# Weight-scale and ternarize passes reordered, their loads issued from another engine's stream, and two normalizations moved to VectorE in a layer of linear attention and ternary feed-forward

### What is the reference?

```python
def layernorm(x, eps=1e-5): return (x - mean(x)) / sqrt(var(x) + eps)      # over the last axis

def attn(x, Wq, Wk, Wv, Wo):
    q = x @ Wq.T;  k = x @ Wk.T;  v = x @ Wv.T
    kvt = jnp.cumsum(k * v, axis=-2) * (sqrt(2048) / 4096)
    return (q * kvt) @ Wo.T

def ternarize_weights(w):
    gamma = jnp.mean(jnp.abs(w))
    return jnp.sign(jnp.round(w / (gamma + EPS))) * gamma

def bitlinear(x, w):                       # absmax quantization of x: 128 levels
    xn = layer_norm(x)                     # eps 1e-6
    return absmax_quant(xn) @ ternarize_weights(w).T

x = x + attn(layernorm(x), Wq, Wk, Wv, Wo)                                  # x: [8, 4096, 2048] f32
y = layernorm(x)
x = x + bitlinear(gelu(bitlinear(y, w_fc)), w_proj)    # w_fc [8192, 2048], w_proj [2048, 8192]
```

### What does the change do?

- Both gamma passes are emitted right behind phase A of tile 0, ahead of phase B, and their chunk loads are issued by ScalarE instead of SyncE.
- Both ternarize passes are emitted behind D2. That of w_fc stays on ScalarE, its loads issued by ScalarE, columns in the outer loop; that of w_proj is two comparisons and a subtraction on VectorE, its loads issued by SyncE, and gives -1, 0, +1, so its gamma isn't halved.
- Loads of ternary weights in E and F wait for the stores of their own group instead of for all.
- Phase A takes statistics of all four blocks first, with one square root, reciprocal and product for the four, and normalizes on VectorE; D2 normalizes on VectorE.

```diff
--- before.py
+++ after.py
@@ -263,7 +263,7 @@
         def p0eng(j):
             return "ve"
 
-        def phase0_gamma(w_in, nrows, ncols, thg, tag):
+        def phase0_gamma(w_in, nrows, ncols, thg, tag, half_gamma=True):
             nchunk_c = ncols // 2048
             nchunks = (nrows // 128) * nchunk_c
             assert nchunks <= 64
@@ -271,7 +271,7 @@
             for j in range(nchunks):
                 r, c = divmod(j, nchunk_c)
                 sl = j % 2
-                ti = dma("sp", s_p0i[sl], p0in(sl),
+                ti = dma("act", s_p0i[sl], p0in(sl),
                          wr_src[r, :, c * 2048:(c + 1) * 2048],
                          wr=[(tag + "p0i", sl)] + p0in_hkeys(sl))
                 emit("act", lambda e, _s=sl, _j=j: e.activation(
@@ -302,8 +302,8 @@
             t3 = emit("ve", lambda e: e.tensor_single_scalar(
                 gtmp[0:1, 1:2], gtmp[0:1, 0:1], -1.0, ALU.mult),
                 rd=[("gtmp0",)], wr=[("gtmp1",)], deps=[t2])
-            t4 = emit("ve", lambda e: e.tensor_single_scalar(
-                gtmp[0:1, 3:4], gtmp[0:1, 2:3], 0.5, ALU.mult),
+            t4 = emit("ve", lambda e, _s=(0.5 if half_gamma else 1.0): e.tensor_single_scalar(
+                gtmp[0:1, 3:4], gtmp[0:1, 2:3], _s, ALU.mult),
                 rd=[("gtmp2",)], wr=[("gtmp3",)], deps=[t1])
             td5 = dma("sp", s_gf, g2_dram, gtmp[0:1, 0:4],
                       rd=[("gtmp0",), ("gtmp1",), ("gtmp2",), ("gtmp3",)],
@@ -311,34 +311,45 @@
             dma("sp", s_gf, thg[:, 0:4], g2_dram[0:1, :].partition_broadcast(128),
                 rd=[("g2dram",)], wr=[(tag + "thg",)], deps=[td5])
 
-        def phase0_tern(w_in, nrows, ncols, thg, tag, outdst):
-            nchunk_c = ncols // 2048
-            nchunks = (nrows // 128) * nchunk_c
+        def phase0_tern(w_in, nrows, ncols, thg, tag, outdst, order, eng, outkey):
             wr_src = w_in.rearrange("(r p) c -> r p c", p=128)
             t_thg = bd.lastw[(tag + "thg",)]
-            for j in range(nchunks):
-                r, c = divmod(j, nchunk_c)
+            for j, (r, c, grp) in enumerate(order):
                 sl = j % 2
                 oa, ob = 2 * sl, 2 * sl + 1
-                eng = p0eng(j)
-                ti = dma("sp", s_p0i[sl], p0in(sl),
+                ti = dma("act" if eng == "act" else "sp", s_p0i[sl], p0in(sl),
                          wr_src[r, :, c * 2048:(c + 1) * 2048],
                          wr=[(tag + "p0i", sl)] + p0in_hkeys(sl))
-                tA = emit("act", lambda e, _s=sl, _o=oa, _t=thg: e.activation(
-                    p0out(_o), p0in(_s), AF.Sign, bias=_t[:, 1:2]),
-                    rd=[(tag + "p0i", sl), (tag + "thg",)] + p0in_hkeys(sl),
-                    wr=[("p0o", oa)] + p0out_hkeys(oa), deps=[ti, t_thg])
-                tB = emit("act", lambda e, _s=sl, _o=ob, _t=thg: e.activation(
-                    p0out(_o), p0in(_s), AF.Sign, bias=_t[:, 0:1]),
-                    rd=[(tag + "p0i", sl)] + p0in_hkeys(sl),
-                    wr=[("p0o", ob)] + p0out_hkeys(ob), deps=[ti])
-                tC = emit("ve", lambda e, _o=oa: e.tensor_tensor(
-                    p0out(_o), p0out(_o), p0out(_o + 1), ALU.add),
-                    rd=[("p0o", ob)] + p0out_hkeys(ob),
-                    wr=[("p0o", oa)] + p0out_hkeys(oa), deps=[tA, tB])
+                if eng == "act":
+                    tA = emit("act", lambda e, _s=sl, _o=oa, _t=thg: e.activation(
+                        p0out(_o), p0in(_s), AF.Sign, bias=_t[:, 1:2]),
+                        rd=[(tag + "p0i", sl), (tag + "thg",)] + p0in_hkeys(sl),
+                        wr=[("p0o", oa)] + p0out_hkeys(oa), deps=[ti, t_thg])
+                    tB = emit("act", lambda e, _s=sl, _o=ob, _t=thg: e.activation(
+                        p0out(_o), p0in(_s), AF.Sign, bias=_t[:, 0:1]),
+                        rd=[(tag + "p0i", sl)] + p0in_hkeys(sl),
+                        wr=[("p0o", ob)] + p0out_hkeys(ob), deps=[ti])
+                    tC = emit("ve", lambda e, _o=oa: e.tensor_tensor(
+                        p0out(_o), p0out(_o), p0out(_o + 1), ALU.add),
+                        rd=[("p0o", ob)] + p0out_hkeys(ob),
+                        wr=[("p0o", oa)] + p0out_hkeys(oa), deps=[tA, tB])
+                else:
+                    tA = emit("ve", lambda e, _s=sl, _o=oa, _t=thg: e.tensor_single_scalar(
+                        p0out(_o), p0in(_s), _t[:, 0:1], ALU.is_ge),
+                        rd=[(tag + "p0i", sl), (tag + "thg",)] + p0in_hkeys(sl),
+                        wr=[("p0o", oa)] + p0out_hkeys(oa), deps=[ti, t_thg])
+                    tB = emit("ve", lambda e, _s=sl, _o=ob, _t=thg: e.tensor_single_scalar(
+                        p0out(_o), p0in(_s), _t[:, 1:2], ALU.is_le),
+                        rd=[(tag + "p0i", sl)] + p0in_hkeys(sl),
+                        wr=[("p0o", ob)] + p0out_hkeys(ob), deps=[ti])
+                    tC = emit("ve", lambda e, _o=oa: e.tensor_tensor(
+                        p0out(_o), p0out(_o), p0out(_o + 1), ALU.subtract),
+                        rd=[("p0o", ob)] + p0out_hkeys(ob),
+                        wr=[("p0o", oa)] + p0out_hkeys(oa), deps=[tA, tB])
                 dst, src_re = outdst(r, c, p0out(oa))
                 dma("pool", s_p0o[sl], dst, src_re,
-                    rd=[("p0o", oa)] + p0out_hkeys(oa), deps=[tC])
+                    rd=[("p0o", oa)] + p0out_hkeys(oa),
+                    wr=[(outkey, grp)], deps=[tC])
 
         def fc_outdst(r, c, srcap):
             dst = wfc_b4[4 * c:4 * c + 4, :, r * 512:(r + 1) * 512]
@@ -405,36 +416,37 @@
             return toks
 
         def phase_A(i, t_xin):
-            t_xnT = {}
             for b in range(NBA):
-                pb = 0
                 for c in range(4):
                     emit("ve", lambda e, _b=b, _c=c, _i=i: e.bn_stats(
                         stA[:, _b * 24 + _c * 6:_b * 24 + (_c + 1) * 6],
                         xsl(_i, _b, _c)),
                         rd=[("x", b, c)], wr=[("stA", b, c)], deps=[t_xin[b]])
-                t_mv = emit("ve", lambda e, _b=b: e.bn_aggr(
+                emit("ve", lambda e, _b=b: e.bn_aggr(
                     mv1[:, 2 * _b:2 * _b + 2], stA[:, _b * 24:(_b + 1) * 24]),
                     rd=[("stA", b, cc) for cc in range(4)], wr=[("mv1", b)])
-                t_sq = emit("act", lambda e, _b=b: e.activation(
-                    r1[:, _b:_b + 1], mv1[:, 2 * _b + 1:2 * _b + 2], AF.Sqrt,
-                    bias=np.float32(1e-5)),
-                    rd=[("mv1", b)], wr=[("r1", b)], deps=[t_mv])
-                t_r = emit("ve", lambda e, _b=b: e.reciprocal(
-                    r1[:, _b:_b + 1], r1[:, _b:_b + 1]), wr=[("r1", b)], deps=[t_sq])
-                t_nm = emit("ve", lambda e, _b=b: e.tensor_scalar(
-                    nm1[:, _b:_b + 1], mv1[:, 2 * _b:2 * _b + 1], r1[:, _b:_b + 1],
-                    -1.0, ALU.mult, ALU.mult),
-                    rd=[("mv1", b), ("r1", b)], wr=[("nm1", b)], deps=[t_r])
-                t_xn = emit("act", lambda e, _b=b, _pb=pb, _i=i: e.activation(
-                    xn[:, _pb * D:(_pb + 1) * D], xsl(_i, _b), AF.Identity,
-                    bias=nm1[:, _b:_b + 1], scale=r1[:, _b:_b + 1]),
+            t_sq = emit("act", lambda e: e.activation(
+                r1[:, 0:NBA], mv1[:, 1:2 * NBA:2], AF.Sqrt, bias=np.float32(1e-5)),
+                rd=[("mv1", bb) for bb in range(NBA)],
+                wr=[("r1", bb) for bb in range(NBA)])
+            t_r = emit("ve", lambda e: e.reciprocal(r1[:, 0:NBA], r1[:, 0:NBA]),
+                       wr=[("r1", bb) for bb in range(NBA)], deps=[t_sq])
+            t_nm = emit("ve", lambda e: e.scalar_tensor_tensor(
+                nm1[:, 0:NBA], mv1[:, 0:2 * NBA:2], -1.0, r1[:, 0:NBA],
+                ALU.mult, ALU.mult),
+                rd=[("mv1", bb) for bb in range(NBA)] + [("r1", bb) for bb in range(NBA)],
+                wr=[("nm1", bb) for bb in range(NBA)], deps=[t_r])
+            t_xnT = {}
+            for b in range(NBA):
+                t_xn = emit("ve", lambda e, _b=b, _i=i: e.tensor_scalar(
+                    xn[:, 0:D], xsl(_i, _b), r1[:, _b:_b + 1], nm1[:, _b:_b + 1],
+                    ALU.mult, ALU.add),
                     rd=[("r1", b), ("nm1", b)] + [("x", b, ee) for ee in range(NED)],
-                    wr=[("xa", pb)], deps=[t_nm, t_xin[b]])
+                    wr=[("xa", 0)], deps=[t_nm, t_xin[b]])
                 t_xnT.update({(b, hh): tk for hh, tk in transpose_block(
-                    lambda _d, _pb=pb: xn[:, _pb * D + _d * 128:_pb * D + (_d + 1) * 128],
+                    lambda _d: xn[:, _d * 128:(_d + 1) * 128],
                     lambda _h, _b=b: xnT[:, _b * D + _h * 1024:_b * D + (_h + 1) * 1024],
-                    [("xa", pb)], lambda _h, _b=b: [("xT", _b, _h)],
+                    [("xa", 0)], lambda _h, _b=b: [("xT", _b, _h)],
                     [t_xn]).items()})
             return t_xnT
 
```

(26 more changed lines are left out.)

### What does the profiler show before the change?

The page is one execution under the profiler, slowest core; times in us unless marked ns, Lnnn a source line. Parts: engine busy times, 40 slices in busy tenths (PEclk is TensorE's granted clock), DMA queues, the critical chain, the costliest instruction groups (busy, mean ns, idle before and its releaser), DMA issues.

```text
span 9051.9 us, 76912 instructions; the slowest of 8 cores (8923.0 to 9051.9 us)
## 1 busy us (share of the span) xinstructions
PE 6165.6 (68%) x28928; PEld 2871.2 (32%) x28928; DVE 1667.6 (18%) x2539; ACT 1256.7 (14%) x1217; POOL 252.4 (3%) x436
## 2 busy tenths in 40 slices
PE   3710000087797869787977888788877888789787
PEld 1300000033343334333433334333433343334333
DVE  1102202111122022201221122112211121112201
ACT  0055655500001000100010001000000000000100
POOL 0001100000000000000000000000000000000000
PEclk9855555589898989898988899889988998778898
DMA  9887776756543743475446544555455535553474
GB/s 162 165 278 200 200 270 222 239 218 248 195 149 153 284 180 129 166 272 187 146 177 232 195 168 185 196 195 186 161 181 211 200 140 194 204 201 115 159 275 171
DMA packets 234371, 1766.92 MB, mean 195 GB/s; under 512 B 20887, under 2 KB 86552, under 8 KB 94744
## 3 DMA queue, kind: packets, MB, share of 16 engines
q1 hardware_dynamic: 98074, 973.42, 30.9%
q0 software_dynamic: 117504, 654.34, 21.6%
q10 hardware_dynamic: 18432, 134.23, 4.3%
HBM read 1443.08 MB, written 117.51 MB: 172 GB/s over the span
## 4 chain that ended last, share of the span: by engine, by line
PE 56%; DMA 26%; DVE 7%; issue 6%; ACT 5%; DVEq 0%; ACTq 0%; SPq 0%; POOLq 0%; POOL 0%
PE pa L626 20%; PE pa L459 13%; DMA wpj<-wpj_b 10%; PE pa L727 6%; PE pa L560 4%; PE pt L727 3%; PE pc L727 3%; PE pt L701 3%; DMA wpj_b<-h 2%; DMA h<-wfct 2%; DMA h<-wpjt 2%; DMA wfc_b<-h 2%; DMA wat<-wfc_b 2%; ACT h L277 1%; ACT h L331 1%
## 5 line engine op out<-in xcount | busy, mean ns | idle before, releaser
L626 PE MATMUL pa<-wat,xnT 128*128 128x512 bf16 x8192 | 1815.7, 386 | 861.5 <-DMA wat<-wfc_b 861.5
L459 PE MATMUL pa<-wat,xnT 128*128 128x512 bf16 x6144 | 1384.0, 390 | 144.5 <-DMA wat<-wk_b 50.1
L626 PEld LDWEIGHTS pa<-wat,xnT 128*128 128x128 bf16 x8192 | 811.9, 99 | 1862.3 <-issue 952.5
L727 PE MATMUL pa<-wpj,qv 128*128 128x512 bf16 x4096 | 1092.8, 391 | 209.5 <-DMA wpj<-wpj_b 208.7
L459 PEld LDWEIGHTS pa<-wat,xnT 128*128 128x128 bf16 x6144 | 613.7, 100 | 912.9 <-issue 291.7
L373 PE MATMUL pt<-cid,xn 128*128 128x128 bf16 x1024 | 119.4, 310 | 1130.0 <-ACT xn L602 842.7
L644 DVE BATCH_NORM_STATS2 stH<-h 128x6 f32<-128x512 bf16 x512 | 331.1, 686 | 1754.1 <-ACT h L636 1754.1
L727 PEld LDWEIGHTS pa<-wpj,qv 128*128 128x128 bf16 x4096 | 397.2, 100 | 760.1 <-issue 368.6
L727 PE MATMUL pc<-wpj,kv 128*128 128x512 bf16 x2048 | 628.7, 389 | 0.0
L727 PE MATMUL pt<-wpj,kv 128*128 128x512 bf16 x2048 | 627.9, 389 | 0.0
L701 PE MATMUL pt<-cid,h 128*128 128x128 bf16 x2048 | 256.5, 307 | 506.9 <-DVE qv L710 307.7
(11 more groups left out here) (68 smaller groups left out, 2609.5 us busy)
## 6 DMA issues: line engine op xcount, KB each, us to landing
wat<-wfc_b POOLq DMA_DIRECT2D x256, 2048.0 KB, 7.5
wpj<-wpj_b SPq DMA_DIRECT2D x256, 2048.0 KB, 8.5
h<-wfct SPq DMA_DIRECT2D x128, 1024.0 KB, 5.4
h<-wpjt SPq DMA_DIRECT2D x128, 1024.0 KB, 6.0
xb<-x SPq DMA_DIRECT2D x32, 1024.0 KB, 11.1
wat<-wk_b SPq DMA_DIRECT2D x32, 1024.0 KB, 10.8
wat<-wk_b ACTq DMA_DIRECT2D x32, 1024.0 KB, 7.2
wat<-wv_b SPq DMA_DIRECT2D x32, 1024.0 KB, 5.8
```

The lines of the kernel that those rows point to most:

```text
L459: tm = emit("pe", lambda e, _sl=sl, _b=b, _d=d, _bk=bank: e.matmul(pa[_bk][:, :], xnT[:, _b * D + _d * 128:_b * D + (_d + 1) * 128], wat_v ...
L626: tm = emit("pe", lambda e, _sl=sl, _gb=gb, _d=d, _bk=bank: e.matmul(pa[_bk][:, :], xqT[:, _gb * D + _d * 128:_gb * D + (_d + 1) * 128], w ...
L727: tok = emit("pe", lambda e, _lb=lb, _dd=dd, _w=wsl, _e=e4, _dp=dprime, _bk=bank: e.matmul(paF_ap(_bk), hqTv(_lb)[:, _dp * 128:(_dp + 1) * ...
```

### How fast was the old version?

| | |
|---|---|
| time, median of 5 | 9006.3 us (8984.6 to 9165.81) |
| the profiled execution's own time | 9053.45 us |
| its span (core 5, the slowest) | 9051.9 us |
| spans of the 8 cores | 8923.0 to 9051.9 us |
| busy PE / PEld / DVE / ACT | 6165.6 / 2871.2 / 1667.6 / 1256.7 us |
| mean granted TensorE clock, die 0 / die 1 | 0.836 / 0.829 |

### What did the forecast say?

The prediction took chunk loads without prefetch, in the stretch before the first feed-forward matmul, to set the change: 9006 + 660 for the later feed-forward - 45 for the norms = 9620 us; it forecast 9600, 8 in 10 between 9400 and 9760.

### Faster or slower?

The kernel now needs 3.2% more time.

The change made the kernel slower: ratio of the times 1.032, 95% interval 1.0253 to 1.0387. Cores of one execution differ, so the start of the feed-forward is also given as the median of the eight cores.

A forecast was written before the change was run, and what follows sets the result against it.

The forecast's parts named there:

- A gamma chunk would cost its landing plus the Abs, 7.5 us: Gamma passes, loads issued by ScalarE: nothing prefetched, so each chunk pays landing 5.2 us, Abs and read-out 2.1, plus issue.
- Both gamma passes, emitted ahead of B (the k, v, q matmuls), push the attention of tile 0 back: Head of kernel: B waits for all 128 chunks, gamma ends near 1200 us, attention and second norm take 295, to 1500.
- The w_fc ternarize would take 9.5 us a chunk, 608 us: The w_fc ternarize pass: landing plus two Signs of 2.0 us, 9.5 us a chunk instead of 5.7, ending at 2105 us.
- The w_proj ternarize would take 360 us: On VectorE, with SyncE's prefetch but serial behind w_fc through shared buffers and GpSimd stream: 5.6 us a chunk, to 2465.
- The start of the feed-forward was thus put 660 us later: Sum of the head's steps: the ternarize passes end at 2465 us, so the first feed-forward phase starts about 660 us later.
- The norms would save 45 us over the run: Normalizing on VectorE saves perhaps 1.3 us a block, 40 us over the run; batching the first norm's statistics gives little.
- The prediction's strongest other side: ScalarE's loads land faster alone, 3.9 us a chunk; feed-forward near 1850 us, kernel about 9000; chances faster 0.03, same 0.03.

### Why was the prediction right in direction and cause, and twice too large?

It forecast 9600 us (9400 to 9760), 6.6% slower. Measured: 3.2% slower (2.5 to 3.9%), 9217.0 to 9341.7 us, below the range. The readings that follow are of core 3 where no median of the cores is named. The measured outcome's main cause is the one that it named, loads that no longer run ahead. With the loads still issued by ScalarE, but each one chunk ahead of its computation, the first feed-forward phase started at 1869.0 us instead of 2138.9, 270 us earlier (243 in the median of the eight cores), and it had started at 1825.4 in the kernel before. With SyncE as the issuer of the loads and all else as changed the ratio to the kernel before fell to 0.9987 (0.9927 to 1.0046). It is the missing second load in flight, not the issuing engine. This fits the Trainium skill, "Trainium Kernel Development and Optimization", section Key Constraints: DMAs issued by SyncE, ScalarE and GpSimd all run on the same 16 DMA engines.

- **A gamma chunk would cost its landing plus the Abs, 7.5 us: wrong, this step failed most.** It took 4.9 us behind the casts. The sum laid landing (5.2) and Abs with read-out (2.1) end to end. But the load of chunk j+1 is issued 0.04 us after the Abs of chunk j starts (506.07 and 506.03 us), since it waits only for the slot that chunk j-1 used: the Abs runs beneath the landing, and the cost is the landing alone. What is lost is the overlap of two landings, 4.9 against 3.8 us. The Trainium skill, "PSUM — Partial Sum Buffer", section Engine vs sequencer instructions, says of instructions that the sequencer carries out itself that it waits only for earlier instructions to be dispatched, not to complete; the 0.04 us agree.
- **Both gamma passes, emitted ahead of B (the k, v, q matmuls), push the attention of tile 0 back: right.** Forecast: B starts near 1200 us, then 295 us to the ternarize pass. Measured: B at 962.3, the pass at 1255, 293 us later. The 240 us between forecast and measurement of B's start are the chunk cost above: behind the casts 102 chunks were to take 765 us, and 86 took about 450; the casts ended at 468 us instead of 406, which took 62 us of that back. The order by itself costs 81 to 94 us in the median of the cores.
- **The w_fc ternarize would take 9.5 us a chunk, 608 us: wrong.** Landing and Signs were laid end to end again. It took 7.3 us, 464 in all (379 in the median of the cores before the change, 465 after), and what paced it was not in the prediction: every store waited for the one before it, through a key that all stores of a group write. With that wait taken away the pass took 44 us less in the median of the cores, and the feed-forward started 49 us earlier (78 on core 3). Load latency wasn't the pace by itself, and yet prefetch alone brought the pass from 472 to 377 us of ScalarE's time with the store chain left in; the stores then landed in 4.6 us instead of 6.8.
- **The w_proj ternarize would take 360 us: a little low.** It took 410 us on core 3, but 368 to 371 on cores 0, 1, 6 and 7 (median of the eight 385), beside 404 before the change. Its stores waited for each other too; what that costs isn't shown, as the spread between cores is as large.
- **The start of the feed-forward was thus put 660 us later; it came 313.5 us later.** Of the 326 us between the forecast start (2465) and the measured one (2138.9) B's late start is about 240 and the w_fc pass 144, less 50 that the w_proj pass took more. Of the two moves, which cost 371 us together (from 1767.8 us with both undone to 2138.9; 366 in the median of the cores), the loads are 245 to 275 and the order 97 to 126 on core 3, depending on which is taken first; in the median of the cores 272 to 285 and 81 to 94. With both undone (loads by SyncE, gamma passes behind the output projection of tile 0) the start is 57.6 us earlier than before the change (52 in the median). About 24 of them are the w_proj pass on VectorE (404 to 380 us in the median). The norms can't be shown to be the rest: with them alone in the kernel before the start was at 1813.9 us in the median, as without them (cores from 1781 to 1852). What gave the rest isn't shown.
- **The norms would save 45 us over the run: too low.** Behind the start of the feed-forward the changed kernel took 60 us less in the median of cores 0 to 3, 92.5 less on core 3. One tile of core 3 became 12.3 us shorter (934.7 to 922.4), and with the new norms alone in the kernel before tiles averaged 923 to 927 us. The second norm gave 3.9 us a tile where 1.3 us a block, 5.2, was forecast (first matmul of the output projection to the first feed-forward one, 92.3 to 88.4 us). The first norm was taken for little, as its last load ends late; it gave over 5: from the last residual add to B, 36.4 us became 31.1. That this comes from paying the steps between VectorE and ScalarE once for four blocks is argued from the code; no run here takes it apart from the move to VectorE.
- The prediction's strongest other side, a chunk of 3.9 us and a time near 9000 us, needed two loads in flight. With each load one chunk earlier in ScalarE's stream one execution took 9012.1 us, so it would have come out that way.

Left open: why the stores of w_fc land in 4.6 to 4.8 us with two loads in flight and each store waiting for the last. The number of loads doesn't explain it alone: with two loads in flight and no such wait (the kernel before, which also goes through w_fc in another order) they took 6.8, with one load 6.8 with the wait and 6.9 without. Open too is why the w_proj pass takes 370 us on some cores and 400 to 410 on others of the same execution. The 7119 us that core 3 took behind the start of the feed-forward with both moves undone, beside 7080 in the changed kernel, lie within the spread of the cores of that execution (7057 to 7123).

### What carries over to other kernels?

When a load moves into the stream of the engine that consumes it, look at where it stands there: right ahead of its own consumer it leaves one load in flight, one item ahead it keeps two, and here that alone was 270 us of 313 (243 of 314 in the median of the cores). Price such a loop as the larger of landing and computation, not as their sum, unless the issue itself waits for the computation that runs. And a dependency key that all writers of a group share is a chain of those writers: look for an engine that waits for its own last store (6.6 of 7.3 us here). The length of such a wait isn't what the chain costs, as other waits take its place: removing it gave back 44 us of 465. And read a difference of tens of microseconds on all cores before it is put down to a cause: one pass of unchanged code took 368 to 410 us on the cores of one execution.

### What did the runs show of the hardware that was not expected?

- Beneath the casts the time to landing of a 1 MB load hardly depended on how many were in flight (11.1 us with one, 10.8 with two), so a second one raised the chunks passed in 340 us from 34 to 53 and slowed a cast from 29.3 to 38.5 us. More loads in flight took a larger share from the other queue.
- The cores that shared a time for the w_proj pass were neighbours: 370.0 and 371.1 us on cores 0 and 1, 407.8 and 409.6 on 2 and 3, 403.2 and 398.9 on 4 and 5, 368.8 and 368.4 on 6 and 7 of the changed kernel.
- A kernel that is slower shows a higher mean granted clock, 0.872 against 0.835 on core 3. Core 3 by stretch: span, busy us of PE, PEld, DVE, ACT and POOL (instructions), granted clock, DMA share, GB/s. The changed kernel, then one stretch of the kernel before:

```profile
0.00:450.00 450.00, 7.46 (x64) 6.50 (x64) 23.70 (x35) 79.56 (x80) 18.86 (x20) 1.00 0.96 172
450.00:950.00 500.00, 0.00 (x0) 0.00 (x0) 18.32 (x10) 178.19 (x178) 0.00 (x0) 1.00 0.57 191
...
1250.00:1700.00 450.00, 1.86 (x16) 1.63 (x16) 78.08 (x67) 239.19 (x124) 45.42 (x61) 0.50 0.77 180
```

```profile
450.00:950.00 500.00, 40.28 (x187) 18.08 (x185) 62.75 (x54) 272.66 (x203) 27.13 (x37) 0.54 0.80 238
```

  The record reads 1.00 through the first 950 us, in which TensorE did next to nothing, and half (the level of 1.2 GHz) only in the idle stretch behind the attention; before, it read 0.54 from 450 to 950 us, behind the attention. The matmuls don't bear the 1.00 out. The first of phase B, right behind that stretch in the changed kernel:

```profile
962.29 3.15 PE L471 MATMUL pa<-wat,xnT 128*128 128x512 bf16 x7 [884.33 <-DMA wat<-wk_b]
```

  Seven took 3.15 us, 450 ns each, where all 768 took 168.87 us, 220 ns each. And 16 transposing matmuls took 1.86 us near 64 us, at a recorded 1.00, as they did near 1119 us of the kernel before, at 0.50. The mean of a span with idle stretches says nothing of speed.
